# A two-layer transformer stack: one tile's linear layer placed ahead of the last value products, and some roundings and one normalisation moved to GpSimd

### Which function is being tuned?

```python
x = layernorm(x + attn0(x))    # (4, 256, 512); 32 query heads of 16, 8 key/value heads, causal softmax, biases
x = layernorm(x + ffn0(x))     # one linear layer: W = q_scales * (q_vals - 128), out = x @ W.T + bias
x = layernorm(x + attn1(x))    # 32 query heads of 128, 8 key/value heads, sqrt-distance ALiBi, w_qkv, w_o
x = layernorm(x + ffn1(x))     # x @ w, w of -1, 0, 1
```

### Which lines change?

`linear0(0)` is issued whole, ahead of the value products of units 13 to 15; before, its second half came behind them. The other tile's output projection is cut in two, and the own tile's second turn (`turn_x`) stands after its first four of twelve matmuls. Unit 15 is normalised on GpSimd in place of VectorE. The hi copies of `qv` pieces 2 and 3 and of `wo0` piece 3 move from ScalarE to GpSimd, which already makes the lo parts; the slots of several of these pieces and of the first bias sum move. On VectorE `x_turn_lo` goes ahead of the last `part_lo`, and `out_lo(1)` and the rest of V0's lo parts go behind the own tile's statistics.

```diff
@@ -44,7 +44,7 @@
 FIRST1 = 2 * NKV
 UNITS = 3 * NKV
 SBUFS = 4
-NORM_DVE = (FIRST1 - 2, FIRST1 - 1)
+NORM_DVE = (FIRST1 - 2,)
 PARTS = 4
 
 
@@ -95,7 +95,9 @@
 W0_DVE = (0, 1, 2, 4, 5)
 W0_POOL = (3, 6, 7)
 WF_AT = {8: 0, 9: 1, 10: 2, 11: 3}
-WF_HI_AT = {10: 0, 11: 1, 12: 2, 13: 3}
+WF_HI_AT = {8: 0, 10: 1}
+WF_HI_ACT = 2
+WF_LO_AT = {9: 0, 10: 1, 11: 2, 12: 3}
 SPLIT1 = 2
 
 
@@ -259,6 +261,7 @@
         xt_loaded, first_loaded = [sem(f"xt_loaded{i}") for i in range(X_PARTS)], sem("first_loaded")
         x_loaded, qs_loaded = sem("x_loaded"), sem("qs_loaded")
         x_hi, x_lo, wf_hi, wf_lo = sem("x_hi"), sem("x_lo"), sem("wf_hi"), sem("wf_lo")
+        wf_hi_pool, wo0_hi_pool = sem("wf_hi_pool"), sem("wo0_hi_pool")
         w0_loaded = [sem(f"w0_loaded{i}") for i in range(len(W0_LOADS))]
         tables_loaded, qv_loaded, wo0_loaded = sem("tables_loaded"), sem("qv_loaded"), sem("wo0_loaded")
         bias_loaded, codes_loaded = sem("bias_loaded"), sem("codes_loaded")
@@ -554,7 +557,10 @@
             nc.scalar.activation(Wh[0][:, k, :], wo0[:, k, :], ACT.Copy).then_inc(wo0_hi, 1)
 
         def wo0_split_lo(pool, k):
-            hold(pool, wo0_hi, k + 1)
+            if k < KC - 1:
+                hold(pool, wo0_hi, k + 1)
+            else:
+                hold(pool, wo0_hi_pool, 1)
             nc.gpsimd.tensor_tensor(Wl[0][:, k, :], wo0[:, k, :], Wh[0][:, k, :].bitcast(F32),
                                     ALU.subtract).then_inc(wo0_lo, 1)
 
@@ -564,11 +570,17 @@
             nc.scalar.activation(Wh[1][:, i, :], qv[:, i, :].bitcast(F32), ACT.Copy).then_inc(wf_hi, 1)
 
         def wf_split_lo(pool, i):
-            hold(pool, wf_hi, i + 1)
+            if i < WF_HI_ACT:
+                hold(pool, wf_hi, i + 1)
+            else:
+                hold(pool, dequantized, i + 1)
+                nc.gpsimd.tensor_copy(Wh[1][:, i, :], qv[:, i, :].bitcast(F32)).then_inc(wf_hi_pool, 1)
+                hold(pool, wf_hi_pool, i - WF_HI_ACT + 1)
             nc.gpsimd.tensor_tensor(Wl[1][:, i, :], qv[:, i, :].bitcast(F32), Wh[1][:, i, :].bitcast(F32),
                                     ALU.subtract).then_inc(wf_lo, 1)
 
-        WO0_SLOTS = {2: 1, 4: 2, 6: 3}
+        WO0_SLOTS = {2: 1, 3: 2, 6: 3}
+        WO0_HI_POOL_AT = 4
 
         HALVES = slice(0, DM // 2), slice(DM // 2, DM)
 
@@ -665,9 +677,11 @@
                     unit_norm(pool, n + 1)
                 if n in WO0_SLOTS:
                     wo0_split_lo(pool, WO0_SLOTS[n])
-                if n in WF_HI_AT:
-                    wf_split_lo(pool, WF_HI_AT[n])
-                if n == 5:
+                if n in WF_LO_AT:
+                    wf_split_lo(pool, WF_LO_AT[n])
+                if n == WO0_HI_POOL_AT:
+                    nc.gpsimd.tensor_copy(Wh[0][:, KC - 1, :], wo0[:, KC - 1, :]).then_inc(wo0_hi_pool, 1)
+                if n == 7:
                     add_bias(pool, 0, 0)
             add_bias(pool, 0, 1)
 
@@ -772,8 +786,6 @@
                     out_hi(act, 0)
                 if n in WF_HI_AT:
                     wf_split_hi(act, WF_HI_AT[n])
-                if n == 5:
-                    wo0_split_hi(act, 3)
 
             def q_hi(g):
                 act.wait_ge(qt_full, g + 1)
@@ -978,15 +990,15 @@
                 if name:
                     split_lo(v, CHUNKS.index(name), pieces)
 
+            x_turn_lo(v, X1_TURN[0])
             part_lo(v, parts_before(FIRST1) - 1)
-            x_turn_lo(v, X1_TURN[0])
             chunk_lo("V0", range(2))
-            out_lo(v, 1)
             linear_sum(v, 0)
             norm_stats(v, LN["ffn0", 0])
             norm_moments(v, LN["ffn0", 0])
+            out_lo(v, 1)
+            norm_apply(v, LN["ffn0", 0], 0)
             chunk_lo("V0", range(2, KC))
-            norm_apply(v, LN["ffn0", 0], 0)
             chunk_lo("V1", range(1))
             attn_sum(v, 1)
             chunk_lo("V1", range(1, 2))
@@ -1257,10 +1269,9 @@
                     project_out0(0, half1)
                 if n == T_WO + 1:
                     project_out0(0, half2)
-            linear0(0, half1)
+            linear0(0)
             for n in range(FIRST1 - 3, FIRST1):
                 values0(n)
-            linear0(0, half2)
 
             def values1(u, steps=whole):
 
@@ -1362,8 +1373,9 @@
                 if STEPS - 1 in steps:
                     last.then_inc(wo_done, 1)
 
-            project_out0(1)
+            project_out0(1, range(KC))
             turn_x(X2_TURN[0], LN["ffn0", 0])
+            project_out0(1, range(KC, STEPS))
             values1(0)
             values1(1, half1)
             turn_x(X1_TURN[1], LN["attn0", 1])
```

### What does the profiler show before the change?

One profiled execution on the slowest core, in us unless ns is written; L12 is line 12 of the kernel. 1 busy time (PEld: TensorE's weight loads), 2 busy tenths in 40 slices (PEclk: granted clock), 3 DMA queues, 4 the chain that ended last, 5 costly groups with the idle time before them and its releaser, 6 DMA issues. The chain is left out here.

```text
span 198.9 us, 3276 instructions; the slowest of 8 cores (195.0 to 198.9 us)
## 1 busy us (share of the span) xinstructions
PE 177.3 (89%) x990; PEld 147.7 (74%) x990; DVE 160.7 (81%) x412; ACT 138.8 (70%) x371; POOL 107.4 (54%) x79
## 2 busy tenths in 40 slices
PE   7985959999998697999998999999999999989950
PEld 5775948888876585787887997888888878866830
DVE  6439589998899858949769678999998999887473
ACT  2557499999999563543893567998897889874200
POOL 8535097899458831474243036457768575835001
PEclk9999699999999789999999999999999999999998
DMA  4980589999940002366652810655565746000001
GB/s 113 280 300 23 120 139 267 250 364 315 333 176 2 3 0 59 152 224 214 211 206 74 315 43 0 211 212 199 226 211 214 234 188 211 0 5 2 0 0 53
DMA packets 6577, 30.57 MB, mean 154 GB/s; under 512 B 928, under 2 KB 1952, under 8 KB 3616
## 3 DMA queue, kind: packets, MB, share of 16 engines
q1 hardware_dynamic: 6128, 29.90, 46.7%
q10 hardware_dynamic: 432, 0.46, 0.8%
HBM read 27.74 MB, written 0.26 MB: 141 GB/s over the span
## 5 line engine op out<-in xcount | busy, mean ns | idle before, releaser
L374 POOL TENSOR_TENSOR scores_sb<-scores_sb,rowrec 128x1024 f32<-128x1024 f32 (+1 forms) x22 | 37.4, 1702 | 44.6 <-DVE rowrec L364 35.7
L357 ACT ACTIVATE scores_sb<-scores_sb,rowmin 128x256 f32<-128x256 f32 (+1 forms) x96 | 44.9, 475 | 9.6 <-DVE rowmin L347 9.4
L538 DVE TENSOR_TENSOR Wl<-raw,Wh 128x512 fp32r<-128x512 f32 x54 | 48.1, 921 | 0.0
L545 POOL TENSOR_TENSOR Wl<-raw,Wh 128x512 fp32r<-128x512 f32 x26 | 38.8, 1507 | 13.8 <-ACT Wh L531 13.8
L531 ACT ACTIVATE Wh<-raw 128x512 fp32r<-128x512 f32 x80 | 44.9, 628 | 1.8 <-PE bank L1203 1.7
L347 DVE CUSTOM_DVE_ANT_0 scores_sb<-bank,tables 128x256 f32<-128x256 f32 (+1 forms) x96 | 31.8, 374 | 4.4 <-issue 2.0
L419 DVE TENSOR_TENSOR PTl<-bank,PTh 128x512 fp32r<-128x512 f32 x40 | 26.6, 681 | 2.2 <-ACT PTh L415 1.9
L407 PE MATMUL bank<-first,scores_sb 128*128 128x128 f32 x160 | 23.6, 279 | 3.4 <-POOL scores_sb L374 1.9
L415 ACT ACTIVATE PTh<-bank 128x512 fp32r<-128x512 f32 x40 | 23.1, 596 | 3.9 <-PE bank L407 3.9
L407 PEld LDWEIGHTS bank<-first,scores_sb 128*128 128x128 f32 x160 | 18.5, 143 | 8.2 <-POOL scores_sb L374 3.2
L357 ACT ACTIVATION_READ_ACCUMULATOR scores_sb<-scores_sb,rowmin 128x1 f32 x96 | 19.2, 200 | 0.0
(11 more groups left out here) (146 smaller groups left out, 426.5 us busy)
## 6 DMA issues: line engine op xcount, KB each, us to landing
raw<-chunks_in SPq DMA_DIRECT2D x20, 1024.0 KB, 5.4
wo<-wo_in SPq DMA_DIRECT2D x1, 1024.0 KB, 12.1
qv<-q_vals_in SPq DMA_DIRECT2D x1, 1024.0 KB, 7.7
qs<-q_scales_in SPq DMA_DIRECT2D x1, 1024.0 KB, 10.3
W0raw<-w_in SPq DMA_DIRECT2D x3, 256.0 KB, 7.2
stacked<-terms_hi SPq DMA_DIRECT2D x4, 192.0 KB, 4.3
scores_sb<-xt_in SPq DMA_DIRECT2D x2, 256.0 KB, 6.4
W0raw<-w_in SPq DMA_DIRECT2D x1, 512.0 KB, 9.9
```

Of the source, the lines that this page charges most:

```text
L357: last = nc.scalar.activation(row, row, ACT.Exp, bias=rowmin[:, i, h:h + 1], scale=-1.0, accum_out=rowsum[:, i, h:h + 1])
L374: nc.gpsimd.tensor_tensor(view, view, scale, ALU.mult).then_inc(norm_done, 1)
L538: nc.vector.tensor_tensor(Wl[s][:, j, :], raw[(c - 2) % SLOTS][:, j, :], Wh[s][:, j, :].bitcast(F32), ALU.subtract).then_inc(w_lo_dve, 1)
L545: nc.gpsimd.tensor_tensor(Wl[s][:, j, :], raw[(c - 2) % SLOTS][:, j, :], Wh[s][:, j, :].bitcast(F32), ALU.subtract).then_inc(w_lo_pool, 1)
```

### How fast was the old version?

| what | measured |
|---|---|
| time of the profiled execution | 200.75 us |
| span of its slowest core (of 195.0 to 198.9) | 198.9 us |
| busy: TensorE, VectorE, ScalarE, GpSimd | 89%, 81%, 70%, 54% |
| 64 to 68 us: TensorE, VectorE, ScalarE, GpSimd busy | 1.87, 3.93, 2.86, 3.12 us |
| 74.6 to 79.8 us: TensorE, VectorE busy | 3.63, 4.51 us |
| 84.2 to 96 us and 96 to 108 us: TensorE busy | 11.43 and 11.97 us |

### What happened to the run time?

New time over old: 1.0077, so slower.

The kernel with the change takes 202.1 us (median of 5 runs, 201.61 to 202.59); the kernel before, run beside it, takes 200.6 us. The ratio is 1.0077, with a 95% interval of 1.004 to 1.0115: the change costs about 1.5 us. Some runs, as one of the kernel before with 211.68 us, fall into a slower state in which the cores of one die run at a lower clock, so ratios and intervals here go by the other runs, while times are medians of all. The profiled execution is 202.1 us, the span of its slowest core, core 2, 200.3 us (before it was core 5 with 198.9 us).

The account below looks back on a forecast made before the run. TensorE hardly idles up to 64 us and is nearly full from 84 to 108; about 0.7 us before the linear layer and 0.5 us of later waits sum to about 1.2 us, mostly reaching the end: 199.6 us, range 197.9 to 201.0.

Parts of the forecast that it names:

- The step that failed: Before the linear layer: GpSimd's two weight copies end near 65 us; linear layer starts near 67.8 instead of 68.55, 0.7 gained.
- The term that was mis-sized there: On GpSimd ahead of rstd: two copies of quantised weights cost about 0.6 us each, so rstd comes about 0.4 us later.
- Unit 15 on GpSimd: Before the linear layer: unit 15's normalisation takes about 1.05 us, against 1.76 us on VectorE beside a GpSimd subtraction.
- The order of the linear layer and the projection: Around the own tile's second turn: of 1.57 us of waits about 0.5 go, some given back at the other tile's turn.
- The half clock: TensorE behind the first two waits: granted clock 0.51 for 3 us, losing about 1.2 us, kept because idle time remains.
- The way named for the other side: GpSimd's added 1.2 us stretches VectorE's unit 14 normalisation and norm_apply, delays rstd over 1 us, lengthens half clock: 201.8 us.

### Why was the prediction wrong?

It forecast 199.6 us, in a range of 197.9 to 201.0 us; the kernel takes 202.1 us. That the move stays within 2% was right.

- **The main cause: GpSimd's queue ahead of rstd.** The step that failed is that the two new copies of quantised weights on GpSimd would end near 65 us, so that rstd (the inverse root of the variance, without which the own tile cannot be normalised) comes 0.4 us later and the linear layer starts 0.7 us earlier. Measured on TensorE from the transposes of unit 8, the first of the narrow units, on the cores at the full clock, the linear layer started 1.30 us later (18.79 us against 17.49). GpSimd works through its program in order, and the change put both copies and both subtractions of the last two pieces of quantised weights ahead of rstd; before, the last piece came behind it, at 65.91 us. The variance was ready at 64.07 us and rstd started at 66.37 us, a wait of 2.3 us against 0.3 us before. With the moves to GpSimd alone, and the old order on TensorE and VectorE, the kernel took 202.25 us, 0.8% more than before by the ratio (the kernel before took 200.31 us in these comparisons); with the two copies back on ScalarE and everything else kept, 199.92 us; with one piece put behind rstd and no work removed, 199.68 us. The Trainium skill, "PSUM — Partial Sum Buffer", section "Engine vs sequencer instructions", calls GpSimd's queue strictly first in, first out; the 2.3 us for which a finished variance waited agree.
- **The term that was mis-sized there.** rstd started 1.9 us later by the timelines of the two slowest cores (66.37 us against 64.49), where 0.4 us were forecast. The copies took 0.61 us each, as forecast from the one copy in the profile before. What the forecast left out stood around them: the slot ahead of unit 12 opened 0.6 us later (its subtraction starts at 58.38 us, that of the piece which stood there before at 57.77), since ScalarE's copy for it came later, each copy is followed by some 0.15 us before the subtraction that needs it, unit 12's normalisation took 1.49 instead of 1.05 us and the last subtraction 1.59 instead of 1.28 us. Together these are about 1.65 us, against the 1.5 us by which the forecast of rstd was off. The last two ran beside VectorE instructions that read two SBUF tensors, the dequantising at 59.51 us and the normalisation of unit 14 at 64.59 us. The Trainium skill, "GPSIMD Engine Reference", section "Specifications", says that GpSimd shares its SBUF interfaces with VectorE and contends with such instructions; that agrees with the 1.49 us. The runs bear it out for unit 14: whichever GpSimd instruction started just behind its normalisation took longer, the last subtraction with the change, the copy with one piece put behind rstd (1.02 instead of 0.61 us), and rstd itself with the two copies back on ScalarE (1.01 instead of 0.55 us).
- **Unit 15 on GpSimd did not gain.** The forecast gave its normalisation there 1.05 us against 1.76 on VectorE, and 1.04 us it took. But the reciprocal that it needs stands behind norm_apply, the own tile's normalisation, on VectorE, and norm_apply waited for rstd, so it started only at 67.72 us.
- **The order of the linear layer and the projection.** The forecast gave the linear layer as one block, and the own tile's second turn ahead of most of the projection, a gain of about 0.5 us in waits, less something given back. That turn (the transposition of the own tile's normalised values) did come 1.7 us sooner after the linear layer's start (6.96 against 8.67 us). All of it was given back: 0.92 us to the eight matmuls of the projection that now stand between that turn and layer 1's value products, and 0.98 us before the other tile's first turn. With the new order alone, and GpSimd's work as before, the kernel lost 0.2 us in these marks and 0.28% of the time by the ratio (the medians are 200.54 and 200.31 us). By the trace, the other tile's sum now waits for the later end of the projection, at 80.37 us; from the sum to that tile's turn it is 5.1 us (5.3 before), a chain over VectorE and GpSimd. TensorE waits 0.26 us for its end, and 0.19 us for the own tile's lo part, which stands behind that sum in VectorE's program. That this chain is the reason is read from the trace and was not tried by itself.
- **The half clock.** The forecast kept one stretch at a granted clock near 0.5, as on the slowest core before, and put its price there at 1.2 us. In the profiled executions the linear layer ran at 1.2 instead of 2.4 GHz for part of its time on 4 of 8 cores with the change, on 1 before, on 6 with the GpSimd moves alone, and on none in the two kernels that shorten the wait for rstd (two copies back on ScalarE, one piece put behind rstd). It costs such a core 1.4 to 1.6 us, and the slowest core sets the time. In the profiled executions that core had it before as well as with the change, so the half clock does not make the 1.5 us between these two; it makes more than half of what the kernels that shorten the wait gain over the changed one. In the changed kernel TensorE had waited 1.16, 1.56 and 0.61 us just before, against 0.81 and 1.22 us in the kernel before. The Trainium skill, "TensorE: Matmul & The Clock Gate", section "What's actually happening", ties the clock to how busy TensorE has been. The counts do not follow the waits strictly: with one piece put behind rstd it waited 1.16 and 1.49 us, and no core lost its clock there. What decides it on a given core stays open.
- **The way named for the other side** was that GpSimd's added work stretches VectorE's instructions and so delays rstd by over 1 us, with 201.8 us. The delay came, but not by that path: VectorE's normalisation of unit 14 took 0.68 us and norm_apply 0.55 us, neither of them stretched; VectorE stood idle for 1.67 us. That 201.8 lies near 202.1 us is luck as far as its path goes.

### What carries over to other kernels?

When work moves to an engine that is half idle, look for the short instruction on that engine that others wait for (here a 0.55 us rstd on one column), and count everything that stands ahead of it in the engine's program, with the waits between dependent instructions; the busy share says nothing on that. Put movable work behind such an instruction: one slot was worth 0.6 us on TensorE at the full clock here, and 2.4 us of the time (202.1 to 199.68 us), since in the profiled execution the cores then also kept their clock in the linear layer. A matmul group pulled forward gains only if the next chain, here the other tile's by the trace, does not wait for what was pushed back.

### What did the runs show of the hardware that was not expected?

- GpSimd and VectorE lengthened each other's instructions, in either direction: in the kernel before VectorE's normalisation of unit 15 took 1.76 us beside a GpSimd subtraction, with the change GpSimd's own went from 1.05 to 1.49 and from 1.28 to 1.59 us, while VectorE's stayed at 0.68 to 0.71 us. In each of these pairs the longer one is the one that started later, by 0.06 to 0.22 us.
- The granted clock fell on some cores and not on others that ran the same program with the same waits: 1 of 8 in the kernel before and 3 of 8 with the new order alone, although the marks up to the linear layer are alike (17.49 and 17.50 us).
- Both kernels that shorten the wait for rstd and keep the rest of the GpSimd moves ran a little faster than the kernel before (ratios 0.9969 with the two copies back on ScalarE, 0.9981 with one piece behind rstd), though their marks from unit 8 to the other tile's first turn are 0.3 and 0.9 us longer. The profiled executions show where: their slowest cores kept the full clock in the linear layer and took 32.28 and 32.83 us for that stretch, the slowest core before 33.47 us, and with one piece behind rstd that core also reached unit 8 0.8 us sooner. The latter is not shown to come from the change, since the mean time to unit 8 differs by 0.7 us between the kernel before and the new order alone too, and the programs of these two are the same up to there.
